# A graph layer's edge pass: the order of the work within a step of twelve tiles

## The edit

The step is reordered on all engines. The rows of the next step's first quarter are scaled by VectorE and those of its second by ScalarE at the end of the present step; ScalarE scales the third quarter at the start of its own step. `er_of` moves behind the sums, ahead of the two windows, and `select` to the end of VectorE's step. The stored group and the masks change places in the DMA queue. With this path (flag 3) the gathers read their indices straight from `fidx_i` and wait for the sums that free their rows; before, ScalarE copied the indices into `idx_ring`. In the feature pass ScalarE places the four el values, before GpSimd did. The first loads of destinations and er windows are issued behind the weight loads. The core of the diff:

```diff
 # gpsimd
-                for q in range(4 * NBLK):
-                    ...
-                    pool.tensor_copy(fout[:, slot, :, F:FE], elr[...]).then_inc(s_el, 1)
...
                 with when(pool, 3):
                     for s in range(SUBS):
-                        gather(s // G, s % G)
+                        i, j = at(s)
+                        for q in range(NQT):
+                            if s >= G:
+                                pool.wait_ge(s_gat, num(i, j, NQT, q + 1 - (G - 1) * NQT))
+                            for u in range(q * QT, (q + 1) * QT):
+                                gather(j * U + u, s_ga[j * NQT + q], fidx_i[:, s * U + u:s * U + u + 1])
 # scalar, step
-                    act.wait_ge(s_ex, num(i, j, 1, 2))
-                    scale(i, j, 0)
-                    if j:
-                        keep(i, j - 1)
-                        index(i, j - 1, NQT - 1)
-                    scale(i, j, 1)
-                    index(i, j, 0)
-                    for k in range(W2):
-                        window_act(act, window_no(i, j, k), *window_pair(i, j, k), BBS[0])
-                    index(i, j, 1)
+                    nxt = after(i, j, 1)
+                    for half in range(2):
+                        scale(i, j, 2, half)
...
                     if not last:
                         act.wait_ge(s_rs, num(i, j, 2, 2))
-                        weigh(*after(i, j, 1))
-                    if j == G - 1:
-                        keep(i, j)
-                        index(i, j, NQT - 1)
+                        weigh(*nxt)
+                    keep(i, j)
+                    for k in range(W2):
+                        if not last:
+                            if k == 0:
+                                act.wait_ge(s_ex, num(*nxt, 1, 2))
+                            scale(*nxt, 1, k)
+                        window_act(act, window_no(i, j, k), *window_pair(i, j, k), BBS[0])
 # tensor, step
                     quarter_sum(i, j, 0)
                     if not last:
                         turn_ends(*nxt)
-                        if not (isinstance(i, int) and i * G + j + 2 >= SUBS):
-                            er_of(*then)
                     quarter_sum(i, j, 1)
-                    for k in range(W2):
-                        if k == W2 - 1:
-                            if not last:
-                                turn_carries(*nxt)
-                            old_row(i, j)
-                        w = window_no(i, j, k)
-                        window_pe(pe, w, window_pair(i, j, k)[0], BBS[0], w + 2)
+                    if not last:
+                        turn_carries(*nxt)
+                    old_row(i, j)
                     quarter_sum(i, j, 2)
...
                     if not last:
                         turn_back(*nxt)
+                    if inside(*then):
+                        er_of(*then)
+                    for k in range(W2):
+                        w = window_no(i, j, k)
+                        window_pe(pe, w, window_pair(i, j, k)[0], BBS[0], w + 2)
 # vector, step
                     if not last:
                         score(*nxt)
                     onehots(i, j, NQT - 1)
-                    if more:
-                        make_turned(*then)
                     if not last:
                         scan(*nxt)
+                    if inside(*then):
+                        make_turned(*then)
...
                     shift_codes(dve, w, los)
-                    scale(i, j)
-                    window_dve(dve, w, window_pair(i, j, 0)[0], 0, los[0])
                     if not last:
                         carry(*nxt)
-                    if more:
-                        select(*then)
-                    window_dve(dve, window_no(i, j, 1), window_pair(i, j, 1)[0], 1, los[1])
-                    if not last:
+                        onehots(*nxt, 0)
                         shift(*nxt, now=(i, j))
-                        onehots(*nxt, 0)
                         onehots(*nxt, 1)
...
+                    window_dve(dve, w, window_pair(i, j, 0)[0], 0, los[0])
+                    if not last:
+                        scale(*nxt)
+                    window_dve(dve, window_no(i, j, 1), window_pair(i, j, 1)[0], 1, los[1])
+                    if inside(*then):
+                        select(*then)
```

More of the change, by code:

```diff
@@ L991, in gnn_kernel @@
         EXT = FE
-        (s_el, s_fm, s_fe, s_hz, s_in, s_pr) = [nc.alloc_semaphore(a) for a in (
-            "el_placed", "feat_summed", "feat_kept", "h_zeroed", "step_buffers_set", "pad_row_stored")]
+        (s_fm, s_fe, s_hz, s_in, s_pr) = [nc.alloc_semaphore(a) for a in (
+            "feat_summed", "feat_kept", "h_zeroed", "step_buffers_set", "pad_row_stored")]
         s_fs = [nc.alloc_semaphore(f"feat_stored{i}") for i in range(2)]
@@ L997, in gnn_kernel @@
          s_bk, s_ex, s_fx, s_rs, s_grp, s_ev, s_hs, s_kc, s_kp, s_dc) = [sem(a) for a in (
-             "idx_ready", "quarter_summed", "quarters_scaled_act", "quarter_scaled_dve", "onehots_ready", "dst_loaded",
+             "idx_ready", "quarter_summed", "quarters_scaled", "first_quarter_scaled", "onehots_ready", "dst_loaded",
              "er_window_loaded", "onehotT_ready", "er_ready", "er_selected", "masks_loaded", "scores_ready",
@@ L1028, in window_pair, with inside @@
             return (W1 + k) % 2, num(i, j, 1, (W1 + k) // 2)
+        def inside(i, j):
+            return not isinstance(i, int) or i * G + j < SUBS
         X1_STEPS = 5
@@ L1038, in chunk, with at, walk @@
             return upto
-        def walk(eng, step, part):
+        def at(s):
+            return s // G, s % G
+        def walk(eng, step, part, begin):
             with when(eng, 3):
+                begin(False)
                 for s in range(SUBS):
@@ L1052, in turn @@
                         step(i, j)
+                begin(True)
                 for c in range(NC):
@@ L1070, in _, with gather, gathers @@
                 pool.wait_ge(s_pr, 16)
[L1072 to L1081, removed]
+                def gather(s, sem_, idx):
+                    pool.indirect_dma_start(
+                        out=ring[:, s, 0:FE], out_offset=None, in_=feat_tab[:, :],
+                        in_offset=bass.IndirectOffsetOnAxis(ap=idx, axis=0)).then_inc(sem_, 16)
                 with when(pool, 3):
                     for s in range(SUBS):
-                        gather(s // G, s % G)
+                        i, j = at(s)
[4 more added lines that the diff above has]
+                                gather(j * U + u, s_ga[j * NQT + q], fidx_i[:, s * U + u:s * U + u + 1])
                 with when(pool, 2):
                     n = turns_of(pool)
+                    def gathers(i, j):
+                        for q in range(NQT):
+                            pool.wait_ge(s_ix, num(i, j, NQT, q + 1))
+                            settle(pool, i)
+                            for u in range(j * U + q * QT, j * U + (q + 1) * QT):
+                                gather(u, s_ga[j * NQT + q], idx_ring[:, u:u + 1])
                     with pool.Fori(0, n) as i:
                         for j in range(G):
-                            gather(i, j)
-                    gather(n, 0)
+                            gathers(i, j)
+                    gathers(n, 0)
             @block.scalar
@@ L1097, in _ @@
                     act.sem_inc(s_stored[slot], 16)
-                for q in range(G * NQT):
-                    act.copy(idx_ring[:, q * QT:(q + 1) * QT], fidx_i[:, q * QT:(q + 1) * QT]).then_inc(s_ix, 1)
                 w = 0
@@ L1108, in _ @@
                                        ).then_inc(s_fe, 1)
-                        act.wait_ge(s_fe, q + 1)
-                        act.wait_ge(s_el, q + 1)
+                        act.copy(fout[:, slot, :, F:FE],
+                                 elr[:, b, 0, 2 * cc * H:(2 * cc + 2) * H].rearrange("p (r h) -> p r h", r=2)
+                                 ).then_inc(s_fe, 1)
+                        act.wait_ge(s_fe, 2 * q + 2)
                         act.dma_start(feat_tab[0:PADSRC * R, :].rearrange("(n r) f -> n r f", r=R)[
@@ L1121, in weigh, with scale @@
                     act.activation(fac[:, 0:H], fac_x[:, 0:H], ACT.Exp).then_inc(s_fx, 1)
-                def scale(i, j, q):
-                    for u in range(QT):
+                def scale(i, j, q, half):
+                    for u in range(half * QT // 2, (half + 1) * QT // 2):
                         s = j * U + q * QT + u
@@ L1128, in scale @@
                             ins = act.activation(a, a, ACT.Copy, scale=ring[:, s, F + h:F + h + 1])
-                    ins.then_inc(s_sa, 1)
+                    if half:
+                        ins.then_inc(s_sa, 1)
                 def index(i, j, q):
@@ L1143, in step @@
                 def step(i, j, last=False):
-                    act.wait_ge(s_ex, num(i, j, 1, 2))
-                    scale(i, j, 0)
-                    if j:
```

(88 more changed lines are left out.)

## The computation

```python
h = jnp.maximum(_layernorm(x, axis=-1), 0.0)                    # 3750 nodes x 256
feat_all = jnp.einsum('ni,rhid->rnhd', h, conv_weights)          # 8 relations, 4 heads of 64
feat_src_e = feat_all[edge_type, edge_src]                       # 63750 edges, sorted by dst
el = jnp.sum(feat_src_e * attn_l[edge_type], axis=-1)
er = jnp.sum(feat_all[edge_type, edge_dst] * attn_r[edge_type], axis=-1)
e = jax.nn.leaky_relu(el + er, negative_slope=0.2)
ex = jnp.exp(e - jax.ops.segment_max(e, edge_dst)[edge_dst])
alpha = ex / jax.ops.segment_sum(ex, edge_dst)[edge_dst]
x = x + jax.ops.segment_sum(alpha[..., None] * feat_src_e, edge_dst).reshape(N, 256) + h_bias
# second layer: h W_in + b_in, three times relu(mean over neighbours @ W_agg + h @ W_self + b), W_out
```

## Baseline

| what | value |
|---|---|
| time, median of 3 | 2745.71 us (2743.1 to 2747.07) |
| profiled execution | 2737.91 us, its span 2735.9 us |
| TensorE busy | 2184.2 us, 80% |
| VectorE busy | 1401.7 us, 51% |
| ScalarE busy | 721.3 us, 26% |
| GpSimd busy | 613.0 us, 22% |
| mean granted TensorE clock | 0.892 of full |

### Profiler output for the unedited kernel

How to read it: one execution, slowest core, us unless ns; L and a number is a source line. 1 busy time by engine, 2 the same in 40 slices (tenths; PEclk the granted TensorE clock), 3 DMA queues, 4 the chain that set the end, 5 groups by cost and what they waited for, 6 DMA issues and landing times. The chain is left out here.

```text
span 2735.9 us, 30357 instructions
## 1 busy us (share of the span) xinstructions
PE 2184.2 (80%) x9258; PEld 1210.8 (44%) x9259; DVE 1401.7 (51%) x3828; ACT 721.3 (26%) x2149; POOL 613.0 (22%) x669
## 2 busy tenths in 40 slices
PE   2368888865777677767777765999989999999999
PEld 1323333334454445444545542444454444544445
DVE  5756667645675666666666654878871010100000
ACT  0223333324444444444444442100000000100000
POOL 4100000036655454546455500000000000000000
PEclk9689999986877877787887787999989999999999
DMA  5043333344444343434343413322222222233332
GB/s 150 7 161 121 121 124 121 125 156 120 119 115 124 91 136 104 133 96 130 107 138 107 118 60 103 104 77 87 82 63 87 87 87 87 85 108 106 108 108 81
DMA packets 249430, 290.33 MB, mean 106 GB/s; under 512 B 53217, under 2 KB 212134, under 8 KB 248998
## 3 DMA queue, kind: packets, MB, share of 16 engines
q1 hardware_dynamic: 195166, 181.12, 21.6%
q0 software_dynamic: 24192, 67.12, 9.4%
q10 hardware_dynamic: 29896, 39.99, 4.1%
HBM read 201.20 MB, written 86.96 MB: 105 GB/s over the span
## 5 line engine op out<-in xcount | busy, mean ns | idle before, releaser
L1902 PE MATMUL PS<-a_sb,y_sb 128*128 128x512 f16 (+2 forms) x4320 | 876.1, 363 | 44.0 <-DVE y_sb L1978 31.4
L1078 POOL DMA_INDIRECT work<-feat_tab,idx_ring x504 | 547.4, 1086 | 434.6 <-ACT idx_ring L1136 292.7
L1902 PEld LDWEIGHTS PS<-a_sb,y_sb 128*128 128x128 bf16 (+1 forms) x4320 | 409.4, 99 | 510.4 <-issue 70.2
L1266 PE MATMUL PS<-work,stg 128*128 128x260 f32 x1008 | 376.2, 539 | 164.6 <-ACT work L1128 111.9
L244 PE MATMUL PS<-side 128*128 128x512 f16 x940 | 258.4, 396 | 151.1 <-ACT side L252 122.6
L1266 PEld LDWEIGHTS PS<-work,stg 128*128 128x128 f32 x1008 | 264.4, 271 | 231.8 <-issue 174.0
L1128 ACT ACTIVATE work<-work 128x64 f32<-128x64 f32 x1344 | 329.6, 335 | 12.7 <-issue 12.5
L234 DVE TENSOR_SCALAR side<-iota_c,col_t 128x512 f16<-128x512 f16 x940 | 329.8, 351 | 0.0
L233 DVE TENSOR_SCALAR side<-iota_c,rel 128x128 f16<-128x128 f16 x940 | 241.1, 256 | 130.5 <-PE PS L244 126.6
L252 ACT ACTIVATE side<-PS 128x512 f16<-128x512 f32 x235 | 137.0, 596 | 461.3 <-PE PS L244 337.7
L1992 DVE TENSOR_TENSOR mean<-PS,rdeg 128x1024 f32<-128x1024 f32 (+1 forms) x24 | 27.2, 1135 | 416.0 <-PE PS L1902 415.7
(11 more groups left out here) (246 smaller groups left out, 1632.2 us busy)
## 6 DMA issues: line engine op xcount, KB each, us to landing
a_sb<-a_tab SPq DMA_DIRECT2D x126, 640.0 KB, 4.3
feat_tab<-stg ACTq DMA_DIRECT2D x120, 260.0 KB, 2.1
a_tab<-side SPq DMA_DIRECT2D x235, 128.0 KB
stg<-dst_tab SPq DMA_DIRECT2D x42, 384.0 KB
work<-feat_tab,idx_ring POOLq DMA_INDIRECT x504
h_tab<-outs SPq DMA_DIRECT2D x42, 130.0 KB
h_tab<-outs SPq DMA_DIRECT2D x1, 4160.0 KB, 16.0
stg<-h_tab SPq DMA_DIRECT2D x8, 520.0 KB
```

Of the source, the lines that this page charges most:

```text
L1078: pool.indirect_dma_start(out=ring[:, s, 0:FE], out_offset=None, in_=feat_tab[:, :], in_offset=bass.IndirectOffsetOnAxis(ap=idx_ring[:, s: ...
L1266: mm = pe.matmul(PS[:, OUTS[j], 0:EXT], onehot[:, t, :], ring[:, j * U + t, 0:EXT], start=(t == 0), stop=(t == U - 1), skip_group_check=True)
L1902: mm = pe.matmul(SUMS(ug, n)[:, f, :], y_sb[l % 2][0:rows_of, kb, s, f * P:(f + 1) * P], a_sb[0:rows_of, load % SLOTS, kb % KB, 0:n], star ...
```

## Timing with the edit

Run time went down by 4.7%.

The changed kernel takes 2623.31 us (median of 10 runs, 2593.13 to 2654.71), the kernel before 2744.04 us beside it (10 runs). The ratio is 0.9528, with a 95% interval of 0.9492 to 0.9565: faster by 4.7%; the two medians lie 121 us apart. The ratio leaves out the two slowest runs of the changed kernel (2648.5 and 2654.7 us), which fell into the chip's slower state. The profiled execution has a span of 2625.2 us, against 2735.9 us.

A forecast was written before the change was run, and what follows sets the result against it. The prediction took TensorE as the engine each edge-pass step turns on, held up by a chain of exponentials, ScalarE's scaling and window waits. Sum: 2745.7 - 126 + 8 = 2628 us, range 2560 to 2700.

The forecast's parts named there:

- Three us a step, 126 us in all: Edge pass: waits removed less stretches added give net 3.0 us a step, 126 us in 42 steps.
- 5.9 us of waits removed: Edge-pass step: waits before the first sum, at the second window and of the turned scores go, 5.9 us together.
- 3.5 for the scaling: First quarter's sum: its wait while ScalarE scales four tiles goes, about 3.5 us a step.
- 1.3 at the second window: Second window: its wait, because VectorE first sat for the er product and then selected, goes; 1.3 us a step.
- 1.1 between exponentials and scores: Turned scores: their wait for the exponentials goes, about 1.1 us a step.
- 2.9 us added: End of step: newly exposed selection and scores (about 2.4 us) plus one shared scratch bank (about 0.5 us).
- 2.4 for selection and scores behind the windows' build: Behind the second window's build: selection and scores become exposed before TensorE can turn the scores, about 2.4 us with handovers.
- 0.5 for the one bank: Both windows: one scratch bank with nothing between them now costs about 0.5 us more a step.
- a danger on the slower side: Er product: TensorE's granted clock stays low there, so it takes 5.33 us instead of 2.87.
- GpSimd does not stop this: Gathers: twelve at 1.10 us with 0.30 us between are 16.8 us a step, under the new 20.4 us.
- 8 us for the later first loads: Start of the pass: first er window and destination rows load behind the weights, costing 8 us once.
- The way to slower: Edge pass: TensorE idle at scores and carries, low clock, small VectorE steps; step 1 us longer, 2796 us; slower 0.09.

## Review

### Why the prediction was right

The forecast was 2628 us, in a range of 2560 to 2700 us; measured were 2623.3 us. The main cause of the gain is the one argued: a step's first sum used to wait for ScalarE to scale its rows, and the change scales them a step ahead, under the er product (which fetches er for a later step) and the windows. TensorE's idle time before the sums fell from 164.6 to 2.0 us. With the scaling alone put back it was 157.5 us, and the kernel took 2754.5 us, ratio 1.0007 to the kernel before: nothing of the gain is left. The new order as a whole gives 3.7% without the direct indices (2641.5 us with ScalarE's index copies put back), against 4.7% with them.

The scaling ahead is what the rest stands on, not the whole. With the er product alone put back among the sums the kernel took 2709.2 us (86 of the 121 us gone). And the old order with the direct indices alone took 2673.2 us, less than either of these half-changed orders. That the number was met so closely is in part luck, as the points show.

Point by point:

- *Three us a step, 126 us in all.* Measured from the first to the last carried row: 23.35 to 20.28 us a step, 126.0 us over 41 steps. The sum was met, but its terms were not all right, and their errors cancelled: the faster four fifths of the steps lost 4.3 us each (6.0 of waits removed, 4.0 added, 2.4 off the sums and the er product), the slowest fifth lost nothing.
- *5.9 us of waits removed* (3.5 for the scaling, 1.3 at the second window, 1.1 between exponentials and scores). Measured between the starts of TensorE's pieces in undisturbed steps: 3.9 us from scores to first sum, 1.35 us from old row to what follows, and some 0.75 us behind the turned-back scores. About 6.0 us: right.
- *2.9 us added* (2.4 for selection and scores behind the windows' build, 0.5 for the one bank). Measured: from the windows to the next piece 6.17 us instead of 2.18, 4.0 us added. Too small. With half the gathers it is 4.07 us, 1.9 us added. So 2.1 of the 4.0 us go with the gathers; the rest was even put too high.
- *No term for the clock.* TensorE's granted clock in the pass went from 0.78 (700 to 1600 us) to 0.83 (700 to 1500 us), between its levels of 1.2 and 2.4 GHz, with TensorE kept busier. Over the sums of four tiles alone, between 664 and 1480 us, it went from 0.65 to 0.84. In both kernels such a sum takes 1.9 to 2.0 us where the upper level is granted and 3.7 us at the lower. The three sums and the er product together need 2.4 us a step less. So the clock gave nearly as much as the whole net sum of the prediction, which had it only as a danger on the slower side.
- *GpSimd does not stop this.* This step failed. The argument was twelve gathers at 1.10 plus 0.30 us, 16.8 us, under a step of 20.4 us. But gathers got longer as VectorE got denser, 1.23 us and so 18.4 us for twelve; and the 20.4 us are a mean with chunk work, while the shortest steps now take 14.0 us. With half the gathers the kernel took 2485.6 us: 138 us hang on them, more than the whole change brought.
- *The indices read in place were given no term.* In the kernel before they are worth 75 us by themselves (2673.2 us). In the new order they are worth about 1.0%. The likely reason is that VectorE no longer stands waiting for the er product in the middle of its step: the direct indices alone take 1.26 us a step from the stretch before the second window, and the new order takes the same stretch away. The prediction had counted that wait, 1.31 us, as removed by the order, so it came out without a term for the indices.
- *8 us for the later first loads.* The first carried row came 12.9 us later. With the loads alone put back it came 10.2 us earlier; the 2615.3 us of that run are not clear of the changed kernel's interval.
- *The way to slower.* It forecast TensorE idle at the scores and the carries, a low clock in the er product, and a step 1 us longer. The idle time at the scores came (94.5 us before the turned scores), the rest did not: 32 of 40 er products ran at the upper level, in about 2.9 us, and steps got shorter.

### What to carry to other kernels

Where a sum waits for a scaling that depends only on something ready a step earlier, the scaling can move under work that doesn't need it, but only if there is such work to fill the other engine: here each of the two moves without the other gave a kernel slower than the old order with the same gathers (2754.5 and 2709.2 against 2673.2 us). Count what a removed wait does to TensorE's clock as a term of its own. When a step gets shorter, set each engine's issue time against the shortest step that the new order allows (14 us), not against the new mean (20 us), and expect its instructions to stretch beside busier neighbours. And a wait that an engine off the critical path has (287.9 us of GpSimd for index copies) can still cost time through something other than late data, so change it alone before calling it free.

### What the runs showed of the hardware

**TensorE's completions can come late beside gathers.** In the kernel before 28 of the 39 er products whose signal is on record are signalled 1 to 6 us behind the end that the profile gives. In the changed kernel most come on time, but nine times (once ahead of the pass) TensorE's modelled work has ended and nothing comes for 6 to 20 us. One of them, in the timeline:

```profile
1235.03 3.99 PE L1236 MATMUL PS<-er_win,stg 128*128 128x32 f32 x24
...
1238.88 2.73 PE L244 MATMUL PS<-side 128*128 128x512 f16 x4
...
1250.95 0.95 POOL L1077 DMA_INDIRECT work<-feat_tab,fidx_i  x1 [0.30 <-issue]
...
1254.63 0.56 DVE L1390 TENSOR_TENSOR tsel<-PS,tmask 128x384 f32<-128x384 f32 x1 [7.97 <-remote]
1254.69 0.60 ACT L252 ACTIVATE side<-PS 128x512 f16<-128x512 f32 x1 [8.97 <-remote]
```

The er product has ended at 1239.02 by the profile and the window at 1241.61, and yet VectorE and ScalarE, which wait for one each, both start at 1254.6. "Remote" means that the semaphore was raised, but by no instruction that the profile shows ending then; the recorded update of the er product's semaphore stands at 1254.53. All nine silences lie in the last part of an unbroken row of gathers, and end between 3 us ahead of and 5 us behind its last gather; with half the gathers none of them is left inside the pass, where the er products are signalled at most 0.5 us late. The Trainium skill, Perfetto Trace Analysis, section Tensor Engine Instruction, says that the profiler estimates a matmul's end and does not observe it; by that rule the end in the row may be early, and the update here agrees, being 15.5 us later. That the late signals hang on the gathers is shown by the run with half of them; by what mechanism stays open.

**Gathers stretch beside VectorE.** None of the 504 gathers of the kernel before took 3 us or more; 29 of the changed kernel's did, up to 4.27 us. They stand where VectorE's scaling, the second window's build and the selection follow each other:

```profile
1117.11 1.21 DVE L1465 TENSOR_TENSOR work<-work 128x1024 f32<-128x1024 f32 x1
...
1117.62 3.40 POOL L1077 DMA_INDIRECT work<-feat_tab,fidx_i  x1 [0.30 <-issue]
...
1120.22 0.56 DVE L1390 TENSOR_TENSOR tsel<-PS,tmask 128x384 f32<-128x384 f32 x1
```

The Trainium skill, SBUF — State Buffer, section SBUF: two separate sides, says that GpSimd can't write the descriptors of a DMA from its own queue while a VectorE instruction in a two-port mode holds the port pair they share, and that such a lock is held for one whole instruction. The trace agrees only in kind: undisturbed gathers take 0.95 us, and this one 3.40 us over 12 VectorE instructions, the longest of 1.21 us, so a wait for a single one does not explain it. In the kernel before a gather over a scaling and a window's build took 1.78 us. No run here changes VectorE's instructions alone, so whether the ports are the cause is not shown.
